# Differential attention in a two-MoE block: GpSimd scales by two per-partition scalars and masks by position, with the loop over heads written out

## What was changed

On GpSimd the addition of a mask to the diagonal block becomes a select by position: where the column's number is above the partition's, NEG is written. The product of lam * z0 with 1 / z1, a 128x1 instruction of its own, and the multiplication of e1 with that product, broadcast as a second tensor, become one instruction that takes both factors as per-partition scalars. On GpSimd, ScalarE, TensorE and VectorE the hardware loop over pairs of heads becomes a Python loop, so that every head has instructions of its own and the head's number is a constant in them.

```diff
@@ GpSimd
             def attention():
+                masked = pool.to_reg(NEG)
...
                     pool.wait_ge(s_exp, 4 + 2 * (8 * h + u) + 1)
-                    pool.tensor_tensor(e0, e0, const[:, C_CAUSAL:C_CAUSAL + P], ALU.add)
-
-                    b = u % UB
+                    pool.affine_select(out=e0, in_=e0, pattern=[[-1, P]], compare_op=ALU.is_ge, fill=masked, base=0, channel_multiplier=1)
                     pool.tensor_tensor(zlam[:, b:b + 1], zsum[:, b, 0:1], lam[:, bass.ds(h, 1)], ALU.mult).then_inc(s_zlam, 1)
                     pool.wait_ge(s_zlam, 8 * h + u + 1)
 
                     pool.wait_ge(s_zrec, 8 * h + u + 1)
-                    pool.tensor_tensor(coef[:, b:b + 1], zlam[:, b:b + 1], zrec[:, b, 1:2], ALU.mult).then_inc(s_coef, 1)
-                    pool.wait_ge(s_coef, 8 * h + u + 1)
-                    pool.tensor_tensor(e1, e1, coef[:, u % UB:u % UB + 1].to_broadcast([P, (t + 1) * P]), ALU.mult).then_inc(s_scaled, 1)
+                    pool.tensor_scalar(e1, e1, zlam[:, b:b + 1], zrec[:, b, 1:2], ALU.mult, ALU.mult).then_inc(s_scaled, 1)
...
-                with pool.Fori(0, H // 2 - 1) as i:
-                    for hh in range(2):
-                        head(2 * i + hh, hh, False)
+                for h in range(H - 2):
+                    head(h, h % 2, False)
@@ ScalarE; TensorE and VectorE likewise
-                with act.Fori(1, H // 2 - 1) as i:
-                    for hh in range(2):
-                        head(2 * i + hh, hh, False, False)
+                for h in range(2, H - 2):
+                    head(h, h % 2, False, False)
```

More of the change, by code:

```diff
@@ L255, in build @@
             zlam = sba("zlam", [P, UB])
-            coef = sba("coef", [P, UB])
             unused = sba("unused", [P, 1])
@@ L341, in build @@
         s_exp = sem("score_region_free")
-        s_coef = sem("second_factor_ready")
         s_scaled = sem("second_scaled")
@@ L544, in scale @@
                     t = TILES[u]
-                    e0 = ex[u % UB][0][:, t * P:(t + 1) * P]
-                    e1 = ex[u % UB][1][:, 0:(t + 1) * P]
+                    b = u % UB
+                    e0 = ex[b][0][:, t * P:(t + 1) * P]
+                    e1 = ex[b][1][:, 0:(t + 1) * P]
                     pool.wait_ge(s_exp, 4 + 2 * (8 * h + u) + 1)
-                    pool.tensor_tensor(e0, e0, const[:, C_CAUSAL:C_CAUSAL + P], ALU.add)
-                    b = u % UB
+                    pool.affine_select(out=e0, in_=e0, pattern=[[-1, P]], compare_op=ALU.is_ge, fill=masked, base=0, channel_multiplier=1)
                     pool.tensor_tensor(zlam[:, b:b + 1], zsum[:, b, 0:1], lam[:, bass.ds(h, 1)], ALU.mult).then_inc(s_zlam, 1)
@@ L993, in attention @@
                 head(1, 1, False, False)
-                with pe.Fori(1, H // 2 - 1) as i:
-                    for hh in range(2):
-                        head(2 * i + hh, hh, False, False)
+                for h in range(2, H - 2):
+                    head(h, h % 2, False, False)
                 head(H - 2, 0, False, False)
@@ L1270, in attention @@
                 head(1, 1, False, False)
-                with dve.Fori(1, H // 2 - 1) as i:
-                    for hh in range(2):
-                        head(2 * i + hh, hh, False, False)
+                for h in range(2, H - 2):
+                    head(h, h % 2, False, False)
                 head(H - 2, 0, False, False)
```

## What the kernel has to compute

```python
energy = jnp.einsum('bqhad,bkhad->bahqk', qd, kd)
energy = jnp.where(causal, NEG, energy)          # NEG = -1e30
scores = jax.nn.softmax(energy / np.sqrt(D), axis=-1)
diff = scores[:, 0] - lam * scores[:, 1]         # lam: one number per head
diff = jnp.where(causal, NEG, diff)
diff = jax.nn.softmax(diff, axis=-1)
att = jnp.einsum('bhqv,bvhd->bqhd', diff, v)
```

## The kernel as it stood

| | |
|---|---|
| time, median of 3 runs | 884.29 us (884.18 to 884.39) |
| profiled execution, span | 881.5 us |
| attention's 16 heads | from about 251 us to about 670 us |
| one head in the steady part | 25.1 us |
| busy over the span: TensorE, VectorE, ScalarE, GpSimd | 683.7, 669.0, 484.7, 478.5 us |
| GpSimd's multiply of e1 (L558) | 128 instructions, 161.2 us |
| GpSimd's mask of e0 (L549) | 128 instructions, 90.6 us |
| VectorE's subtraction (L1236) | 128 instructions, 129.4 us |
| VectorE's shift and scale (L1244) | 128 instructions, 99.5 us |

### One profiled run, no edit

The page is one execution under the profiler, slowest core; times in us unless marked ns, Lnnn a source line. Parts: engine busy times, 40 slices in busy tenths (PEclk is TensorE's granted clock), DMA queues, the critical chain, the costliest instruction groups (busy, mean ns, idle before and its releaser), DMA issues.

```text
span 881.5 us, 16135 instructions
## 1 busy us (share of the span) xinstructions
PE 683.7 (78%) x4824; PEld 578.0 (66%) x4824; DVE 669.0 (76%) x1531; ACT 484.7 (55%) x1132; POOL 478.5 (54%) x730
## 2 busy tenths in 40 slices
PE   4039999964748988888888888888986706999992
PEld 4039999952336766666666666666665506999992
DVE  5516656636979999999999999999995743667553
ACT  2105556421267777777787777777863113456440
POOL 1431221413438888889988888888980170222311
PEclk9999999995988999999999999999997756999997
DMA  9666466951000000000000000000000024463404
GB/s 267 177 208 208 126 220 217 226 179 44 0 1 1 1 2 1 1 0 0 0 0 0 0 0 0 0 0 0 1 1 1 0 89 155 147 231 127 134 10 155
DMA packets 47637, 64.56 MB, mean 73 GB/s; under 512 B 4214, under 2 KB 41082, under 8 KB 47600
## 3 DMA queue, kind: packets, MB, share of 16 engines
q1 hardware_dynamic: 43760, 55.78, 20.9%
q0 software_dynamic: 3840, 8.32, 2.7%
HBM read 47.37 MB, written 18.91 MB: 75 GB/s over the span
## 4 chain that ended last, share of the span: by engine, by line
PE 51%; DVE 16%; issue 13%; ACT 10%; DMA 5%; POOL 4%; SPq 1%; ACTq 0%; DVEq 0%; POOLq 0%
PE ps L967 8%; ACT exps_ L698 6%; PE ps L928 6%; PE ps L852 5%; PE ps L853 5%; PE ps L851 5%; PE ps L833 4%; PE ps L834 4%; PE ps L835 4%; PE ps L942 4%; DVE nmax L1224 4%; DMA dispatched<-zeros 3%; DVE exps_ L1244 3%; POOL dispatched L486 2%; ACT weightsT L712 1%
## 5 line engine op out<-in xcount | busy, mean ns | idle before, releaser
L698 ACT ACTIVATE exps_<-ps,nmax 128x1024 f32<-128x1024 f32 (+7 forms) x256 | 190.3, 743 | 68.4 <-DVE nmax L1224 67.6
L1224 DVE TENSOR_REDUCE nmax<-ps 128x1 f32<-128x1024 f32 (+7 forms) x256 | 190.1, 743 | 10.1 <-PE ps L929 9.8
L558 POOL TENSOR_TENSOR exps_<-exps_,coef 128x1024 f32<-128x1024 f32 (+7 forms) x128 | 161.2, 1259 | 10.0
L506 POOL DMA_INDIRECT xpert_rows_by_assignment<-ysb,place x48 | 56.7, 1182 | 197.1 <-ACT ysb L634 191.7
L928 PE MATMUL ps<-kst,qst 128*128 (+4 forms) x384 | 131.1, 409 | 26.1 <-ACT exps_ L698 25.1
L967 PE MATMUL ps<-weightsT,vst 128*32 128x128 f32 x1152 | 150.4, 277 | 0.0
L1138 DVE SCALAR_TENSOR_TENSOR hlo<-ps,hhi 128x320 fp32r<-128x320 f32 x128 | 63.0, 492 | 92.3 <-ACT hhi L626 92.3
L1236 DVE CUSTOM_DVE_ANT_0 exps_<-exps_ 128x1024 f32<-128x1024 f32 (+7 forms) x128 | 129.4, 1011 | 0.9 <-POOL exps_ L558 0.9
L967 PEld LDWEIGHTS ps<-weightsT,vst 128*32 128x32 f32 x1152 | 115.8, 110 | 20.3 <-issue 11.3
L942 PE MATMUL ps<-const,exps_ 128*128 128x128 f32 x576 | 99.0, 282 | 29.5 <-DVE exps_ L1244 29.3
L626 ACT ACTIVATE hhi<-ps 128x320 fp32r<-128x320 f32 x128 | 56.0, 437 | 119.7 <-PE ps L835 119.7
(11 more groups left out here) (138 smaller groups left out, 1286.7 us busy)
## 6 DMA issues: line engine op xcount, KB each, us to landing
w1raw<-in_L_ffn_w SPq DMA_DIRECT2D x16, 1024.0 KB, 6.1
w2raw<-in_L_ffn_w SPq DMA_DIRECT2D x16, 1024.0 KB, 8.9
dispatched<-zeros SPq DMA_DIRECT2D x2, 2570.0 KB, 22.7
dsp<-dispatched SPq DMA_DIRECT2D x16, 257.0 KB, 5.4
rows<-xpert_rows_by_assignment SPq DMA_DIRECT2D x16, 256.0 KB, 4.6
dsp<-dispatched SPq DMA_DIRECT2D x16, 128.5 KB, 5.5
xpert_rows_by_assignment<-zeros SPq DMA_DIRECT2D x1, 2048.0 KB, 9.9
x<-in_L_attn_x SPq DMA_DIRECT2D x2, 512.0 KB, 4.0
```

The lines of the kernel that those rows point to most:

```text
L558: pool.tensor_tensor(e1, e1, coef[:, u % UB:u % UB + 1].to_broadcast([P, (t + 1) * P]), ALU.mult).then_inc(s_scaled, 1)
L698: act.activation(ex[u % UB][s][:, 0:n], score_region(u, s)[:, 0:n], ACT.Exp, bias=nmax[:, u % UB, s:s + 1], scale=1.0, accum_out=zsum[:, u ...
L1224: dve.tensor_reduce(nmax[:, u % UB, s:s + 1], score_region(u, s)[:, 0:n], AX_X, ALU.max, negate=True).then_inc(s_nm, 1)
```

## Measured

Change in run time: -2.8%.

| | before | after |
|---|---|---|
| time, median | 884.23 us (882.14 to 884.39) | 859.42 us (858.11 to 859.79) |
| ratio, 95% interval | | 0.9721 (0.9700 to 0.9743) |
| profiled execution, span | 881.5 us | 857.4 us |
| busy: TensorE, VectorE, ScalarE, GpSimd | 683.7, 669.0, 484.7, 478.5 us | 680.7, 620.3, 482.8, 373.0 us |

The kernel became 24.8 us faster. TensorE and ScalarE worked as long as before; GpSimd lost 105.5 us of busy time and VectorE 48.7 us, although no instruction of VectorE was changed.

The account below looks back on a forecast made before the run. VectorE was taken to set the pace, busy 24.76 of a head's 25.10 us, partly blocked behind GpSimd. A gain of 2.0 us over about 15.5 heads is 31 us: 884.3 - 31 = 853 us, range 836 to 873.

Parts of the forecast that it names:

- The blocked pair: VectorE's 512-column subtraction behind GpSimd's 1024-column multiply: of its 2.33 us, about 1.8 us was waiting for GpSimd.
- The multiply: GpSimd's scaling by two scalars runs like a copy, 1.04 us instead of 1.89 for 1024 columns, saving 3.8 us a head.
- The mask: GpSimd's masking of the diagonal block: stays one short instruction, counted as equal to its 0.71 us.
- The share that reaches VectorE: Of the 5.7 us a head that GpSimd loses, a third, 2.0 us, was time VectorE spent blocked behind it.
- The way from VectorE to the head: VectorE's 2.0 us was taken whole as each head's gain, over about 15.5 heads, 31 us.
- the cap: TensorE's 21.71 us of work in a head limits the gain to 3.4 us a head.
- The small product: GpSimd's separate product instruction goes: 0.24 us in each of 8 units, 1.9 us a head.
- The written-out loop: Writing out the loop over heads was counted as nothing.
- The way to the other side: Select or two-scalar scaling much dearer than a copy; selects at 1.5 us would end at about 890 us; slower 0.09.

Follow-up runs that it names:

- e1: Not a run but a buffer of the kernel: the tensor that GpSimd multiplies by the product of lam * z0 with 1 / z1.

## Afterwards

### Why the prediction was right, and where its terms were off

**The main cause.** VectorE set the pace of attention, and part of its busy time was being held up: its instructions from SBUF to SBUF waited, after their start, for an instruction of GpSimd to end. One 256-column shift took 1.04 us before and 0.40 after, for the same work. The change made GpSimd's multiply shorter (1.89 us to 1.20 for 1024 columns). VectorE's subtraction and shift fell from 228.9 to 178.9 us with no change of their own, while its row maxima, which read PSUM, stayed at 190 us. When nothing but the form of the multiply was changed, from a broadcast tensor to two scalars, in a kernel with the loop written out and the mask by select, the time fell by 2.8% of the original, from 894.3 us to 869.7. With the loop written out and the mask still added, the scaling in one instruction took it from 883.0 us to 862.8. An extra 512-column copy on GpSimd, for which nothing waits, put 24 us back on VectorE's two lines (10 on the shift, which meets the copy itself, and 14 on the subtraction, which meets GpSimd's other instructions at other moments) and 7.5 us on the time of the changed kernel. The Trainium skill, page "SBUF — State Buffer", section "SBUF: two separate sides", says that GpSimd and VectorE share a pair of ports as an exclusive lock for a whole instruction, and that the one that starts first gets it. The traces agree in the main: a 512-column subtraction that began 0.11 us behind a 1024-column multiply ended 0.55 us after it, and 0.53 us after it in the changed kernel, where it began 0.93 us behind. They do not bear out that the one with the earlier recorded start always wins: a 256-column multiply 0.09 us ahead of a subtraction was held up, and so was a shift 0.20 us ahead of a memset.

**The time.** 853 us was forecast and 859.4 measured, 24.8 us less than before instead of 31. The direction and the mechanism, VectorE blocked behind GpSimd's instructions, were right. That the total came out so close is partly luck, as the terms below missed on both sides.

**The blocked pair.** Of the 2.33 us of the 512-column subtraction, about 1.8 were read as waiting. With little or nothing in its way such a subtraction takes 0.67 to 0.75 us (the shortest single one and the shortest mean of all runs), so the multiply cost it 1.6 to 1.7. The sum did not use this number.

**The multiply: over-sized.** It was priced like a copy, 1.04 us for 1024 columns, to save 3.8 us a head. It took 1.20 us and saved (161.2 - 120.7) / 16 = 2.5. In part it is itself held up: the 256-column multiply averages 1.35 us, longer than the one of 768 columns at 0.99.

**The mask: under-sized in length, wrong in sign when alone.** It was counted as unchanged at 0.71 us. It averages 0.46 and takes 2.0 us a head from GpSimd. With the loop written out and this select alone, though, the kernel took 894.3 us, 1.1% more than before. GpSimd then had its multiply ready in time, started it just ahead of VectorE's subtraction and held that up: the 768-column subtraction rose from 0.95 to 1.56 us on average. Before, GpSimd often came just behind it and waited itself, which cost nothing. The 384-column one rose more, from 0.62 to 1.56. The step that fails here is that GpSimd's savings are worth a fixed share on VectorE. Beside the two-scalar scaling the select did no harm: without it the kernel took 862.8 us, with it 859.4, though the intervals of the two overlap.

**The share that reaches VectorE: under-sized.** A third of GpSimd's 5.7 us was put at 2.0 us a head. GpSimd's busy time fell by 105.5 / 16 = 6.6 us and VectorE's by 48.7 / 16 = 3.0, nearly half of that.

**The way from VectorE to the head: left out but for the cap.** Of those 3.0 us VectorE gave 1.4 back, as its wait for TensorE's scores rose from 10.1 to 33.0 us over the 16 heads. A head came down from 25.1 us to 23.3 or 23.5. The two errors largely cancel: a net 1.6 us where 2.0 was forecast.

**The small product.** Counted with GpSimd's time, at 0.24 us in each unit. Without it and its handover the kernel took 859.4 us instead of 869.7 with the two-scalar multiply in both; that is about a quarter of the way from the kernel with the select alone (894.3 us) to the full change.

**The written-out loop.** Counted as nothing; alone it took 882.96 us, 0.26% less (interval 0.11 to 0.41%).

**The way to the other side.** A dearer new form was named as the danger, with about 890 us. The two-scalar form is not dear; the one-scalar form next to it is: 2.85 us for 1024 columns, 908.4 us in all, with GpSimd the slowest engine. About 890 us was reached without any dear form, at 894.3 with the select alone, by the order of the starts.

### What to carry to other kernels

- Busy time of VectorE can be waiting: compare instructions of one form with each other, and look in GpSimd's timeline wherever one is longer than the rest. Shortening GpSimd's long instructions is then worth time even where it has slack.
- Who comes first matters beside how long it runs. A faster GpSimd can do harm if it makes its long instruction start just ahead of an instruction of the engine that sets the pace; a part that helps in the whole can hurt alone (the select: +1.1% alone, while the kernel with all parts was the fastest).
- Time each form of a GpSimd instruction before choosing it; a form with fewer operands isn't the cheaper one by that.

### What the runs showed of the hardware that was not expected

- GpSimd's multiply of 128x1024 fp32 by a per-partition factor took 2.85 us with one scalar, 1.89 with the factor as a broadcast tensor and 1.20 with two scalars. The Trainium skill, page "GPSIMD Engine Reference", section "4.1 Engine selection", has instructions with one tensor input at roughly line rate; if the copy's 1.04 us for this size stands for that rate, the two-scalar form comes near it and the one-scalar form does not, and there the measurement decides.
- A positional select of 128x128 took 0.29 us where nothing held it up, the addition of a mask tensor 0.45.
- A memset on GpSimd, which reads nothing, cost as much as a copy of the same size (866.89 and 866.95 us). A 768-column shift of VectorE that began 0.03 us behind it took 0.90 us instead of 0.66, and an 896-column one that began 0.20 us ahead of it took 1.21 instead of 0.75, where a copy in the same place was itself held up, 1.00 us for 0.60. The Trainium skill, page "SBUF — State Buffer", section "Who interferes with whom", has a VectorE instruction in a 2-port mode contend with GpSimd, and names tensor_scalar, which the shift is, among those that can enter one. That the shift was held up agrees; no trace shows which mode it ran in.
- Two subtractions that began 0.34 us behind a memset took 0.28 and 0.42 us, as long as with nothing in their way; one that began 0.08 us behind a copy took 0.68 instead of 0.28.
